# Spreading VectorE's per-batch work over the slots of an attention pipeline

### What is the reference?

```python
xn = layernorm(x)
q, k, v = split(xn @ w_attn.T)                    # 32 heads of 128, rotary on q and k
attn = softmax(where(causal, q @ k.T / sqrt(128), -inf))
y = attn @ v
# a prefix of 10 adapter rows, with keys ak and values av of its own
y = y + (gating * softmax(q @ ak.T / sqrt(4096))) @ av
s = y @ w_proj.T
# feed-forward gate: rows and queries kept by centroid hits
g = silu(where(query_sel[:, None] & row_sel[None, :], xn @ weight.T + bias, 0))
out = x + s * g
```

### Which lines change?

VectorE does the same operations in another order. With n the slot, i its number in the head:

- `scale_batch` is cut: the factors and the first two of the five multiplications stay in slot 5b + 5, the other three (`scale_units`) go to slot 5b + 6, after that slot's minimum. The signal that lets the batch's transposition start comes after the fifth, as before.
- the two rotations go from i = 5 and 10 to 7 and 12, the two gates from i = 15 and 0 to 17 and 2, the prefix probabilities from i = 5 to 6.
- ScalarE's tanh for the gates goes one slot later (i = 16 and 1), and the queue's store of a finished gate goes from i = 2 to i = 4.

```diff
-            if i == 2 and 0 < h < H:
+            if i == 4 and 0 < h < H:
                 store_g(h)
...
-            for x in range(5):
+
+        def scale_units(b, x0, x1):
+            par = b % 2
+            for x in range(x0, x1):
                 un = UNITS[(5 * b + x) % NS]
                 pv = pb[par][:, un["col"]:un["col"] + 512 * un["n"]]
                 t = e.tensor_scalar(out=pv, in0=pv, scalar1=gu[:, x:x + 1], scalar2=None, op0=ALU.mult)
-            t.then_inc(sem["scd"], 1)
+            if x1 == 5:
+                t.then_inc(sem["scd"], 1)
...
-        for n in range(NSLOT + 1):
+        for n in range(NSLOT + 2):
             h, i = n // NS, n % NS
             if n < NSLOT:
                 smallest(n)
...
             if n and n % 5 == 0:
                 scale_batch(n // 5 - 1)
-            if n < NSLOT and i == PS_UNIT + 1:
+                scale_units(n // 5 - 1, 0, 2)
+            if n > 5 and n % 5 == 1:
+                scale_units(n // 5 - 1, 2, 5)
+            if n < NSLOT and i == PS_UNIT + 2:
                 prefix_prob(h)
-            if i == 0 and 0 < h < H:
+            if i == 2 and 0 < h < H:
                 gates(h, 1)
             if h + 1 < H:
                 for t in range(2):
-                    if i == filler_end(t) + 1:
+                    if i == filler_end(t) + 3:
                         query(h + 1, t)
-                if i == filler_end(2) + 1:
+                if i == filler_end(2) + 3:
                     gates(h + 1, 0)
...
-            if i == 0 and 0 < h < H:
+            if i == 1 and 0 < h < H:
                 gate_tanh(h, 1)
-            if h + 1 < H and i == filler_end(2) + 1:
+            if h + 1 < H and i == filler_end(2) + 2:
                 gate_tanh(h + 1, 0)
```

### What does the profiler show before the change?

One profiled execution on the slowest core, in us unless ns is written; L12 is line 12 of the kernel. 1 busy time (PEld: TensorE's weight loads), 2 busy tenths in 40 slices (PEclk: granted clock), 3 DMA queues, 4 the chain that ended last, 5 costly groups with the idle time before them and its releaser, 6 DMA issues.

```text
span 6991.3 us, 88979 instructions; the slowest of 8 cores (6971.8 to 6991.3 us)
## 1 busy us (share of the span) xinstructions
PE 6218.7 (89%) x31752; PEld 2825.4 (40%) x31752; DVE 3602.8 (52%) x6426; ACT 1298.2 (19%) x2530; POOL 85.3 (1%) x165
## 2 busy tenths in 40 slices
PE   1499999999999999999999899777778777877799
PEld 0144444444444444444444344343434333334344
DVE  4754454464545545454543213666666666666321
ACT  0111101111111111111110001333333333333100
POOL 0000000000000000000000000000000000000000
PEclk9999999999999999999999999988888888888899
DMA  6699999856545755545533625766666666666765
GB/s 188 161 227 235 208 221 219 235 192 186 164 144 175 220 176 167 174 158 173 197 111 117 123 99 108 141 136 137 133 139 135 136 136 137 135 137 135 178 170 148
DMA packets 1038692, 1138.14 MB, mean 163 GB/s; under 512 B 813920, under 2 KB 895792, under 8 KB 960688
## 3 DMA queue, kind: packets, MB, share of 16 engines
q1 hardware_dynamic: 1015072, 964.59, 50.4%
q0 software_dynamic: 23184, 167.86, 14.2%
HBM read 954.52 MB, written 194.66 MB: 164 GB/s over the span
## 4 chain that ended last, share of the span: by engine, by line
PE 75%; DVE 13%; issue 5%; DMA 3%; ACT 2%; SPq 1%; DVEq 1%; ACTq 0%
PE ps L647 26%; PE ps L639 25%; PE ps L710 7%; PE ps L787 6%; DVE arena L1127 3%; PE ps L747 3%; DVE arena L1093 3%; PE ps L611 2%; PE ps L778 2%; ACT arena L1249 2%; PE ps L609 2%; DMA arena<-x_tm 1%; PE ps L672 1%; DMA st_d<-arena 1%; SPq L492 1%
## 5 line engine op out<-in xcount | busy, mean ns | idle before, releaser
L647 PE MATMUL ps<-arena 128*128 128x512 bf16 x8192 | 1815.4, 380 | 34.9 <-DVE arena L872 34.9
L639 PE MATMUL ps<-arena 128*128 128x512 bf16 x8192 | 1825.5, 380 | 0.0
L647 PEld LDWEIGHTS ps<-arena 128*128 128x128 bf16 x8192 | 782.8, 98 | 1002.5 <-issue 91.9
L639 PEld LDWEIGHTS ps<-arena 128*128 128x128 bf16 x8192 | 782.4, 98 | 959.1 <-issue 59.8
L710 PE MATMUL ps<-arena 128*128 128x512 bf16 x4096 | 1099.7, 412 | 0.7 <-DVE arena L872 0.7
L1093 DVE TENSOR_REDUCE arena<-ps 128x1 f32<-128x1024 f32 (+1 forms) x640 | 702.8, 1115 | 654.0 <-PE ps L753 405.3
L1249 ACT ACTIVATE arena<-ps,arena 128x1024 bf16<-128x1024 f32 (+1 forms) x640 | 657.2, 1027 | 1397.6 <-DVE arena L1093 1375.8
L870 DVE TENSOR_TENSOR arena<-ps,arena 128x512 f32<-128x512 f32 x320 | 220.8, 690 | 1134.4 <-PE ps L639 887.7
L747 PE MATMUL ps<-arena 128*128 128x512 bf16 x1152 | 387.3, 410 | 458.7 <-ACT arena L1249 458.4
L922 DVE TENSOR_TENSOR arena<-arena 128x512 bf16<-128x512 f32 x512 | 352.0, 688 | 765.9 <-ACT arena L1209 765.9
L1209 ACT ACTIVATE arena<-arena 128x512 bf16<-128x512 f32 x512 | 320.7, 626 | 1978.3 <-DVE arena L909 1912.7
(11 more groups left out here) (88 smaller groups left out, 2674.1 us busy)
## 6 DMA issues: line engine op xcount, KB each, us to landing
arena<-wbf SPq DMA_DIRECT2D x192, 1024.0 KB, 7.1
arena<-x_tm SPq DMA_DIRECT2D x128, 1024.0 KB, 7.9
arena<-x_fm SPq DMA_DIRECT2D x256, 512.0 KB, 4.6
arena<-w_kv POOLq DMA_DIRECT2D x64, 1024.0 KB, 18.1
wbf<-arena SPq DMA_DIRECT2D x64, 1024.0 KB, 21.0
kT_d<-arena SPq DMA_DIRECT2D x256, 128.0 KB, 5.6
v_d<-arena SPq DMA_DIRECT2D x256, 128.0 KB, 2.7
arena<-xh_d SPq DMA_DIRECT2D x32, 1024.0 KB, 15.4
```

Of the source, the lines that this page charges most:

```text
L639: t = e.matmul(out=acc, lhsT=ring[piece_slot(p)][:, cc * 128:(cc + 1) * 128], rhs=xs[g][:, cc * 512:(cc + 1) * 512], start=(cc == 0), stop ...
L647: t = e.matmul(out=acc, lhsT=xs[g][:, c0:c0 + 128], rhs=ring[piece_slot(p)][:, (cc % 8) * 512:(cc % 8 + 1) * 512], start=(cc == 0), stop=( ...
```

### How long did it take before?

| | |
|---|---|
| time, three runs (us) | 6988.35, 7298.91, 7645.55 |
| median (us) | 7298.91 |
| profiled execution: time, span of its slowest core (us) | 6992.92, 6991.3 |
| spans of the other cores (us) | 6971.8 to 6985.5 |
| mean granted TensorE clock of the cores | 0.961 to 0.962 |
| busy over the span | PE 6218.7 us (89%), DVE 3602.8 (52%), ACT 1298.2 (19%) |
| chain that ended last, by engine | PE 75%, DVE 13%, issue 5%, DMA 3%, ACT 2% |

### What happened to the run time?

Change in run time: -6.6%.

The kernel became faster: 0.934 of the time before, 95% interval 0.930 to 0.938. The fastest executions took 6530.35 and 6529.21 us where the kernel before took 6988.35 and 6991.19, some 460 us less; the forecast was 6640 (6480 to 6880), 350 us less. In some executions the cores of one die or of both are granted a lower clock and take longer; the ratio leaves these out, the medians (7021.16 us after, 7145.05 before) do not, and the profiled one of the kernel after (6692.11 us) is such on cores 4 to 7. What follows is read from core 0 of each kernel (after: span 6523.0 us, clock 0.988), but for the page of the kernel before, which is that of its core 4 (span 6991.3 us, clock 0.961).

What follows compares the result with a forecast made beforehand. Bound: TensorE's stop each batch behind VectorE's 5.6 us block. Batches of 17.5 us become 14.8 (14.4 plus slow clock), saving 2.7 us in about 128 batches, 350 us off 6992.92: about 6640 us, between 6480 and 6880.

Steps and rivals of the forecast that it cites:

- the clock falls behind each stop: In attention, TensorE is granted 0.64 of its clock for 4.7 us behind the stop, costing 1.7 us more.
- one block cut in three: At a batch's end, VectorE's 5.6 us block becomes about 3, 1.2 and 2.5 us, with minima of 1.2 between.
- TensorE's two slots of lead: In attention, TensorE runs at most two slots ahead; following this lead through one batch gave about 14.4 us.
- two stops of 1.6 us: Small TensorE stops remaining in each attention batch after the change, as both engines have nearly the same load.
- 14.8 us for a batch: Attention batch after the change: about 14.4 us, with some slow clock allowed for; saving 2.7 us a batch.
- the first piece: First part of VectorE's divided block at a batch's end, factors and two multiplications, taken as about 3 us.
- TensorE's own work: TensorE's own attention batch, 17.5 less the 3.6 stop and 1.7 of slow clock: about 12.2 us.
- the 14.4: Attention batch in us after the change, with two stops of 1.6, before allowing for some slow clock.
- The other side: Argument against the gain: the transposition starts a slot later and takes 6.42 us, so TensorE's values could wait for it.
- The forecast's way to no gain: Values wait 2.5 us or more per batch for the transposition and drop the clock: about 7000 us; slower 0.03, within 2% 0.08.
- four slots lie between: Reason given for holding unlikely that the values' wait for the transposition reaches 2.5 us or more in each batch.

### Why was the prediction right, and where a term was off?

**The main cause.** The kernel is faster because TensorE no longer stands still at the end of every batch of five slots. Before, VectorE did the softmax factors, the five multiplications and a rotation or a gate in one block, 5.6 us long where it ends with a gate (core 4: the factors begin at 5006.05 us, the next minimum at 5011.67). TensorE can be two slots ahead and then has no PSUM banks for scores, so it stopped for 311.7 us in 86 batches of core 0's trace, 3.62 us each. After the change it stops 1.23 us: 31.7 us in 108 batches on ScalarE's exponential and 100.7 us on the transposition. That is 2.4 of the 3.55 us that a batch became shorter (17.44 to 13.89), and 128 batches of 3.55 us are 454 us, close to the measured 460.

**The rest is the clock.** The forecast said that the clock falls behind each stop and that this costs 1.7 us a batch, most of which would come back. The page bears it out: the same 9856 matmuls of filler, scores and values took 147.7 us less in sum (core 4 before, core 0 after), 1.15 us a batch, and 2.40 + 1.15 is the whole 3.55, as nearly as batches can be counted in 1500 us (to about 1%). The mean granted clock of attention rose from 0.89 to 0.98. In the chain of waits of the kernel before (core 4), behind a stop and in the next slot (start, us, what):

```profile
5016.25 2.56 PE ps L710 x6
...
5019.67 1.51 PE ps L710 x7
```

One filler matmul takes 0.427 us behind the stop and 0.216 a slot later, half the time: the levels of 1.2 and 2.4 GHz. The Trainium skill, "TensorE: Matmul & The Clock Gate", section "What's actually happening", says the same of the gate: it passes half or all of the pulses, and how busy the array has been recently sets which. By that rule a stop costs more than its length; this trace agrees, with 1.15 us on top of 2.40.

**Which part did it.** Moving the rotations, gates and prefix probabilities away from the batch's end, with the tanh and the store that follow the gates, gives the whole gain: with all five multiplications left together the kernel took 0.932 (0.929 to 0.936) of the time before. Which of the moved pieces gives how much was not tried. Cutting the multiplications in two and moving nothing gave 0.968 (0.965 to 0.970). The forecast judged the change as one block cut in three, and did not tell the parts apart.

**The terms that were off, and some luck.** For what would be left, the forecast followed TensorE's two slots of lead through one batch, with a block cut into pieces of 3, 1.2 and 2.5 us, and found two stops of 1.6 us, 3.2 in all, and 14.8 us for a batch with 0.4 of slow clock in it. The stops measured 0.29 us on the exponential and 0.93 on the transposition, 1.23 in all, and the batch 13.9. One reason can be read: the first piece, factors and two multiplications, was sized at 3 us. In the kernel before, factors and all five took 3.3 us (5006.05 to 5009.38) and three of the five 1.2, which leaves 2.2, and 2.3 is what the piece takes in the kernel after (5010.10 to 5012.37). Whether that alone overrated the stops was not tested. TensorE's own work, set at 12.2 us, was about right: 1361.54 / 108 = 12.6 us busy, the rest of the slow clock included.

The forecast's figures also do not add up: 12.2 of work and 3.2 of stops are 15.4 us, not the 14.4 that it went on with. By its own terms it would have come to 15.8 us a batch and about 6775 us, still faster and still inside its range. So stops overrated by 2.0 us a batch and a sum 1.0 too small partly cancel, and leave the 0.9 us (128 x 0.9 = 115) that make up the missing 110 us. That 6640 came this close to 6530 is in part luck; the place of the stop, its cause and the clock behind it are not.

**The other side was real, but smaller.** The forecast's way to no gain was a transposition that comes too late, at 2.5 us a batch. It does come late, since it starts a slot later: TensorE waited for it 0.3 us in all of 1500 us before, and 100.7 us after, 0.93 a batch. The forecast held such a wait for unlikely, as four slots lie between, and put the transposition at 6.42 us. Both were too kind. TensorE is up to two slots ahead of VectorE, so in the batch's end shown only two lay between: after the transposition's start at 5001.82 us TensorE wrote the scores of three slots, and was ready to read it at 5008.78, 7.0 us later. It landed after 8.83 us; the median from issue to landing was 8.0 us before and is 7.4 after. With the values read eleven slots behind the scores the wait falls to 5.2 us and the kernel to 0.921 (0.917 to 0.925), 91 us less. At the measured ratios 60 to 90 us of that are the price of the late transposition, as the eleventh slot took about 30 us off the kernel before too, where there was no such wait. It was the cut that caused it: with the multiplications uncut the wait was 31.8 us, and with the cut alone, nothing moved, 131.6 us. And it ate the cut's worth: at ten slots cut and uncut are alike (0.934 and 0.932, the intervals overlap), at eleven the cut is worth 0.931 - 0.921, some 70 us. On the kernel before, the eleventh slot alone gave 0.996 (0.992 to 0.999).

The transposition does not run alone: in the 1500 us the DMA engines are busy 0.90 of the time, where it was 0.68 before. The Trainium skill, "Trainium Kernel Development and Optimization", section "Key Constraints", says that DMAs of all issuing queues share the same 16 DMA engines and interleave. By the median the transposition did not get slower with it, so the later start and TensorE's faster pace are what the runs show; that the loads beside it delay it is possible but not shown, as its time without them was not tried.

### What carries over to other kernels?

Where an in-order engine stands in a ring of double buffers, look at its longest block between two of the short operations that the ring waits for, not at its busy share: VectorE's work stayed the same, and spreading it took 460 us off. Move whole pieces to light slots first, and before cutting one, ask what its end releases: the cut postponed a DMA that had little slack, and paid only once the reader was moved back a slot as well. Count the slack on the reading engine, which may be slots ahead, and up to the landing. A stop of TensorE is priced with the slow matmuls behind it, here about half as much again (1.15 us on 2.40).

### What did the runs show of the hardware?

Short stops alone cost next to no clock here: with the multiplications uncut TensorE stopped 164 times in 1500 us on the exponential, for at most 2.5 us, and the granted clock was 1.00. With the whole change the exponential's stops were a third in sum, but the longest wait for the transposition was 4.2 us, and the clock was 0.98. So at about the same stopped time a batch (1.26 and 1.23 us) the kernel with the longer stops had the lower clock. Two short ones close together went with a slow stretch too: behind stops of 1.29 and 2.01 us with 0.6 us of matmuls between them, six filler matmuls took 2.77 us in place of 1.46.

The DMA engines carried 182 GB/s at a busy share of 0.94 in the fastest kernel, and 135 at 0.68 in the one before; a share of 0.90, in the whole change at ten slots, was not yet a bound, since taking one wait away raised both.
